# Two heads of layer 1 at a time, on one written-out order

## What was changed

One string, `ORDER1`, writes out the order of all work of layer 1, and TensorE, ScalarE and VectorE each walk it. A step is now a pair of heads with both blocks (`S` scores, `T` turns, `A` values, `P` output projection, `w` a part of the gate, `e` the gate's exponential). Both blocks' scores of one head share a bank, so scores use two banks in place of four; the signal to VectorE comes once for each pair of heads. Turns of both blocks stand back to back, and so do the values; `T` of a pair follows `S` of the next one, and `A` follows `T` of the next one. The fillers rotate through banks 2, 3 and 7 from the first one on. The hidden layer's fillers move between the steps, and the odd halves of v ahead. ScalarE does the exponentials of the second block after its drain of k (for the first and the last pair, at once). The dummy transposes between the layers go from 49 to 59, and eight more run right after the turned input of layer 1.

```diff
-        BUSY = [24, 0, 49]
+        BUSY = [24, 0, 59]
+        BESIDE_XT = 8
...
-        pre1 = [("xT", 0, "act"), ("q", 0, "dve"), ("k", 0, "act")]
-        pre1 += [("v", 2 * part, "dve" if part % 2 else "act") for part in range(3)]
-        pre1 += [("q", 1, "dve")]
-        pre1 += [("hid", i, "act") for i in range(NI)]
-        NPRE1 = len(pre1)
-        pre1 += [("k", 1, "act")]
-        for p in range(2, 6):
-            pre1 += [("q", p, "dve"), ("k", p, "act")] + [("mlp", p - 2, "dve")] * (p - 2 < BLOCKS)
-        pre1 += [("v", 1, "act"), ("v", 3, "dve"), ("q", 6, "dve"), ("k", 6, "act"), ("v", 5, "act"),
-                 ("q", 7, "dve"), ("k", 7, "act"), ("pick", 0, "dve")]
-        nth1, seen1 = {}, {"act": 0, "dve": 0}
-        for n, (kind, c, eng) in enumerate(pre1):
+        ORDER1 = ("xqkvSvvqkh"
+                  "SqkhhTh"
+                  "SqkvTA"
+                  "SqkvTA"
+                  "SqkvTAc"
+                  "SqkmTA"
+                  "SqkmTAe"
+                  "SwTAw"
+                  "wPPPPPwTAPPAP")
+        KINDS1 = {"x": "xT", "q": "q", "k": "k", "v": "v", "h": "hid", "m": "mlp", "c": "pick"}
+        VALUE_PARTS = [0, 2, 4, 1, 3, 5]
+        walk1, fills1, seen1, nth1 = [], [], {"act": 0, "dve": 0}, {}
+        counts1 = dict.fromkeys(ORDER1, 0)
+        for token in ORDER1:
+            at = counts1[token]
+            counts1[token] += 1
+            if token not in KINDS1:
+                walk1.append((token, at))
+                continue
+            kind = KINDS1[token]
+            c = VALUE_PARTS[at] if kind == "v" else at
+            eng = {"xT": "act", "k": "act", "hid": "act", "v": "dve" if c // 2 % 2 else "act"}.get(kind, "dve")
             seen1[eng] += 1
-            nth1[kind, c] = (n, seen1[eng], eng)
+            nth1[kind, c] = (len(fills1), seen1[eng], eng)
+            walk1.append(("fill", len(fills1)))
...
-        BANKS1 = [0, 1, 2, 3, 4, 5, 6, 7, 4, 5, 6]
...
+        FILL_BANKS = (2, 3, 7)
...
-        T_LAG, V_LAG = 3, 4
...
+        def s_ps(b, g):
+            return ps[:, g, KW * b:KW * (b + 1)]
...
+                if kind == "xT":
+                    keep_busy(pe, BESIDE_XT, 4)
...
+            def scores(p):
+                for kind in ("q", "k"):
+                    pe.wait_ge(drained1[nth1[kind, p][2]], nth1[kind, p][1])
+                if p > 0:
+                    pe.wait_ge(s_masked, 2 * BLOCKS * p)
+                for b in range(BLOCKS):
+                    for g in range(2):
+                        rows = slice(HD1 * g, HD1 * (g + 1))
+                        mm = pe.matmul(s_ps(b, g), qT1[rows, p, P * b:P * (b + 1)],
+                                       kT1[rows, p, KX * b:KX * b + KW], start=True, stop=True)
                 mm.then_inc(s_filled, 1)
-            def turn(n):
-                pe.wait_ge(normed, n + 1)
-                if n >= 2:
-                    pe.wait_ge(pT_drained[PT_ENG[n % BLOCKS]], pT_count(n - 2))
-                for g in range(2):
+            def turn(p):
+                for b in range(BLOCKS):
+                    n = BLOCKS * p + b
+                    pe.wait_ge(normed, n + 1)
+                    if p > 0:
+                        pe.wait_ge((pT_drained_dve, pT_drained_act)[b], p)
+                    for g in range(2):
+                        for h in range(2):
+                            first, size = HALVES[b][h]
+                            mm = pe.transpose(ps[0:size, 4 + b, P * (2 * g + h):P * (2 * g + h + 1)],
+                                              p1[:, n % NSLOT, g, first:first + size], ident[:, :])
+                    mm.then_inc(pT_filled, 1)
+            def values(p):
+                if p % (NP1 // 2) == 0:
+                    for part in range(3):
+                        k, count, e = nth1["v", 2 * part + 2 * p // NP1]
+                        pe.wait_ge(drained1[e], count)
+                if p > 0:
+                    pe.wait_ge(out1_drained, p)
+                for b in range(BLOCKS):
+                    n = BLOCKS * p + b
+                    pe.wait_ge((pT_drained_dve, pT_drained_act)[b], p + 1)
                     for h in range(2):
-                        first, size = HALVES[n % BLOCKS][h]
-                        mm = pe.transpose(ps[0:size, 4 + n % 2, P * (2 * g + h):P * (2 * g + h + 1)],
-                                          p1[:, n % NSLOT, g, first:first + size], ident[:, :])
-                mm.then_inc(pT_filled, 1)
-            def values(n):
-                p, b = n // BLOCKS, n % BLOCKS
-                pe.wait_ge(pT_drained[PT_ENG[b]], pT_count(n))
-                if b == 0 and p == NP1 // 2:
-                    for part in range(3):
-                        k, count, e = nth1["v", 2 * part + 1]
-                        pe.wait_ge(drained1[e], count)
-                if b == 0 and p > 0:
-                    pe.wait_ge(out1_drained, p)
-                for h in range(2):
-                    for g in range(2):
-                        mm = pe.matmul(ps[HD1 * g:HD1 * (g + 1), 6, P * b:P * (b + 1)],
-                                       v1[0:HALVES[b][h][1], b + h, P * p + HD1 * g:P * p + HD1 * (g + 1)],
-                                       pT[0:HALVES[b][h][1], n % NPT, P * (2 * g + h):P * (2 * g + h + 1)],
-                                       start=(h == 0), stop=(h == 1))
+                        for g in range(2):
+                            mm = pe.matmul(ps[HD1 * g:HD1 * (g + 1), 6, P * b:P * (b + 1)],
+                                           v1[0:HALVES[b][h][1], b + h, P * p + HD1 * g:P * p + HD1 * (g + 1)],
+                                           pT[0:HALVES[b][h][1], n % NPT, P * (2 * g + h):P * (2 * g + h + 1)],
+                                           start=(h == 0), stop=(h == 1))
...
-            for n in range(NPRE1):
-                if n == FIRST_SCORES:
-                    scores(0)
-                fill1(n)
-            for n in range(STEPS + V_LAG):
-                for m in fillers(n)[:1]:
-                    fill1(m)
-                if n == 1:
-                    pe.wait_ge(act1_drained, before1["act"])
-                    pe.wait_ge(dve1_drained, before1["dve"])
-                if 0 < n < STEPS:
+            for token, n in walk1:
+                if token == "fill":
+                    fill1(n)
+                elif token == "S":
                     scores(n)
-                for m in fillers(n)[1:]:
-                    fill1(m)
-                for p in range(2 * (n - STEPS), min(2 * (n - STEPS + 1), NP1 - 1)):
-                    if p >= 0:
-                        project(p)
-                if 0 <= n - T_LAG < STEPS:
-                    turn(n - T_LAG)
-                if n >= V_LAG:
-                    values(n - V_LAG)
-            project(NP1 - 1)
+                elif token == "T":
+                    turn(n)
+                elif token == "A":
+                    values(n)
+                elif token == "P":
+                    project(n)
...
+            def exponentials(p, b):
+                n = BLOCKS * p + b
+                for g in range(2):
+                    act.wait_ge(s_masked, 2 * n + g + 1)
+                    s = p1[:, n % NSLOT, g, :]
+                    act.activation(s, s, ACT.Exp, scale=-1.0, bias=nmax1[:, n % NSLOT, g:g + 1],
+                                   accum_out=rsum1[:, n % NSLOT, g:g + 1]).then_inc(exped, 1)
+            second_left = None
+            for token, n in walk1:
+                if token == "fill" and fills1[n][2] == "act":
+                    drain1(n)
+                elif token == "S":
+                    exponentials(n, 0)
+                    second_left = n
+                elif token == "T":
+                    dst, frm = drain_pT(act, n, 1)
                     act.activation(dst, frm, ACT.Copy).then_inc(pT_drained_act, 1)
-                if n == GATE_AT:
+                elif token == "e":
                     act.wait_ge(dve1_drained, nth1["mlp", BLOCKS - 1][1])
                     act.activation(ez1, z1, ACT.Exp, scale=-1.0).then_inc(ez1_done, 1)
+                if second_left is not None and (token == "fill" and fills1[n][0] == "k" or token == "S" and n in (0, NP1 - 1)):
+                    exponentials(second_left, 1)
+                    second_left = None
...
+            scored = inverted = 0
+            for token, n in walk1:
+                if token == "fill" and fills1[n][0] == "xT":
+                    make_xk()
+                elif token == "fill" and fills1[n][2] == "dve":
+                    drain1(n)
+                elif token == "S":
+                    if inverted < scored:
+                        reciprocals(inverted)
+                        inverted += 1
+                    mask(n)
+                    scored += 1
+                elif token == "T":
+                    dst, frm = drain_pT(dve, n, 0)
                     dve.tensor_copy(dst, frm).then_inc(pT_drained_dve, 1)
```

(152 more changed lines are left out.)

## The computation

```python
xn = _layernorm(x)
qkv = xn @ w_qkv                                   # 128 -> 3 x 16 x 64
scores = einsum('bhid,bhjd->bhij', q, k) / 8
attn = softmax(where(mask, scores, -inf))
s = einsum('bhij,bhjd->bhid', attn, v) @ w_out
g = silu(relu(xn @ W1 + b1) @ W2 + b2)             # 128 -> 512 -> 128
x = x + s * g
```

## Where the time went without the edit

| what | value |
|---|---|
| time, median of 3 runs | 244.1 us (243.81 to 250.89) |
| profiled execution: time, span of its slowest core (core 3) | 245.4 us, 243.6 us |
| spans of the eight cores | 240.6 to 243.6 us |
| mean granted TensorE clock of core 3 | 0.979 |
| TensorE matmul busy | 217.9 us (89%) |
| VectorE busy | 171.2 us (70%) |
| ScalarE busy | 150.7 us (62%) |
| GpSimd busy | 104.7 us (43%) |

### Profiler output for the unedited kernel

One profiled execution on the slowest core, in us unless ns is written; L12 is line 12 of the kernel. 1 busy time (PEld: TensorE's weight loads), 2 busy tenths in 40 slices (PEclk: granted clock), 3 DMA queues, 4 the chain that ended last, 5 costly groups with the idle time before them and its releaser, 6 DMA issues.

```text
span 243.6 us, 5008 instructions; the slowest of 8 cores (240.6 to 243.6 us)
## 1 busy us (share of the span) xinstructions
PE 217.9 (89%) x1791; PEld 105.6 (43%) x1791; DVE 171.2 (70%) x450; ACT 150.7 (62%) x291; POOL 104.7 (43%) x174
## 2 busy tenths in 40 slices
PE   6389875898999999999999899999889989999994
PEld 6254342322323234243233223557384546555682
DVE  3797654699998699999998997551582355585632
ACT  4339256686777786868986888554522665645720
POOL 5146888999999829920000190030000033222420
PEclk9959999999999999999999999999997999999999
DMA  5941376654000299950003500000000000000000
GB/s 139 178 69 25 99 150 133 107 96 69 3 0 4 44 203 305 214 193 0 3 0 122 141 4 0 4 0 3 0 0 3 0 0 0 0 4 0 4 0 22
DMA packets 11926, 14.26 MB, mean 59 GB/s; under 512 B 2573, under 2 KB 10302, under 8 KB 11390
## 3 DMA queue, kind: packets, MB, share of 16 engines
q1 hardware_dynamic: 10546, 13.05, 23.7%
q10 hardware_dynamic: 1356, 0.90, 1.4%
HBM read 8.21 MB, written 0.40 MB: 35 GB/s over the span
## 4 chain that ended last, share of the span: by engine, by line
PE 68%; DVE 17%; ACT 7%; issue 3%; DMA 3%; SPq 0%; DVEq 0%; ACTq 0%
PE ps L1039 12%; DVE tile_max L1170 10%; PE ps L1027 8%; PE ps L895 7%; PE ps L1521 4%; PE ps L1494 3%; DMA x_sb<-x_in 3%; PE ps L1505 3%; PE ps L1469 3%; PE ps L891 3%; PE ps L975 3%; PE ps L1005 2%; PE ps L985 2%; PE ps L929 2%; PE ps L1463 2%
## 5 line engine op out<-in xcount | busy, mean ns | idle before, releaser
L813 ACT ACTIVATE probs<-ps 128x656 f32<-128x656 f32 x128 | 85.5, 717 | 29.3 <-PE ps L1027 28.5
L1170 DVE TENSOR_REDUCE tile_max<-ps 128x1 f32<-128x512 f32 x140 | 88.5, 685 | 6.8 <-PE ps L895 5.3
L1039 PE MATMUL ps<-probs,arena 128*9 128x328 f32 x512 | 47.5, 442 | 0.4 <-ACT probs L813 0.2
L1436 POOL TENSOR_TENSOR rot_x<-rot_x,rinv 128x408 f32<-128x408 f32 x16 | 13.9, 866 | 56.5 <-DVE rinv L1662 56.4
L1027 PE MATMUL ps<-qop,arena 64*128 64x328 bf16 x256 | 35.4, 305 | 1.4 <-ACT probs L813 1.1
L895 PE MATMUL ps<-arena,qop 64*128 64x512 bf16 x128 | 24.4, 379 | 5.1 <-DVE scan_max L1271 2.2
L1027 PEld LDWEIGHTS ps<-qop,arena 64*128 64x128 bf16 x256 | 11.7, 93 | 30.4 <-ACT probs L813 17.1
L1592 ACT ACTIVATE rot_x<-rot_x,nmax 128x204 f32<-128x204 f32 x32 | 14.6, 457 | 13.2 <-DVE nmax L1656 13.2
L689 POOL TENSOR_TENSOR partsK<-partsK,xqT 128x1024 f32<-128x1024 f32 x3 | 7.0, 2378 | 33.8 <-DMA partsK<-gate_rows 33.8
L895 PEld LDWEIGHTS ps<-arena,qop 64*128 64x128 bf16 x128 | 7.2, 93 | 21.9 <-DVE tile_max L1170 15.7
L1656 DVE CUSTOM_DVE_ANT_0 rot_x<-ps,masks 128x204 f32<-128x204 f32 x32 | 10.6, 368 | 5.9 <-PE ps L1494 4.8
(11 more groups left out here) (214 smaller groups left out, 369.8 us busy)
## 6 DMA issues: line engine op xcount, KB each, us to landing
arena<-partsK SPq DMA_DIRECT2D x42, 64.0 KB, 2.4
wqkv_sb<-wqkv_in SPq DMA_DIRECT2D x1, 1536.0 KB, 10.9
partsK<-gate_rows SPq DMA_DIRECT2D x1, 1536.0 KB, 7.9
w_in<-rot_x SPq DMA_DIRECT2D x2, 528.0 KB, 5.5
x_sb<-keep_in SPq DMA_DIRECT2D x1, 1056.0 KB, 10.8
x_sb<-x_in SPq DMA_DIRECT2D x4, 256.0 KB, 8.2
arena<-ones SPq DMA_DIRECT2D x2, 512.0 KB, 11.8
we_sb<-we_in SPq DMA_DIRECT2D x1, 512.0 KB
```

The lines of the kernel that those rows point to most:

```text
L813: act.activation(probs[:, e % NPROBS, :, :], exp_ps[e % 2], ACT.Exp, scale=SC0).then_inc(probs_ready, 1)
L1039: mm = pe.matmul(av_ps[32 * j:32 * j + SUM, :], vst[:, KPS * kk + i, 2 * p + g, :], probs[:, (2 * s + i) % NPROBS, g, :], start=(kk == 0), ...
L1170: dve.tensor_reduce(to, ring(j), AX.X, ALU.max).then_inc(ring_drained, 1)
L1436: pool.tensor_tensor(p, p, rinv1[:, n % NSLOT, :].unsqueeze(2).broadcast_to([P, 2, KW]), ALU.mult)\
```

## On the chip

The kernel now needs 3.0% less time.

The changed kernel takes 236.5 us (median of four runs, 236.22 to 237.95) against 244.3 us, a ratio of 0.970 with a 95% interval of 0.965 to 0.975: 3% faster, where 2.0 us had been forecast and 7.8 us came. One of the four executions behind the 244.3 us was a slow one, of 250.89 us; without it the median before is 244.1 us and the gain 7.6 us. The profiled execution's spans went from 240.6 to 243.6 us down to 233.1 to 235.7 us.

The account below looks back on a forecast made before the run. Where the change acts, TensorE was taken to set the time, through its work, idle gaps and clock. Gains of 1.4 - 0.5 + 0.4 + 0.7 = 2.0 us gave 242.1 us, range 240.5 to 244.3 us.

Parts of the forecast that it names:

- the switches between groups: TensorE in layer 1: turns cost 0.56 us behind scores, 0.44 us behind a filler; up to eight savings, 0.7 us gained.
- The clock: TensorE around layer 1's turned input: mean granted clock 0.64 from 186 to 190 us; filling the gaps gains 1.4 us.
- The overrun: Dummy transposes around layer 1's turned input: they outlast the two gaps by about 0.2 and 0.3 us, 0.5 us lost.
- The start of the steps: 194 to 198 us: TensorE idles 1.06 us waiting for ScalarE; earlier first scores close part of it, 0.4 us gained.
- The other side: Layer 1's steps: scores handed over once per pair delay exponentials, TensorE waits 0.8 us in each of seven; 247.7 us.

## Looking back

### Why the prediction was wrong

It forecast 242.1 us with a range of 240.5 to 244.3 us; the kernel takes 236.5 us. The main cause of the gain is that TensorE changes its mode 28 times in layer 1 in place of 61. A mode is the part of the array that a group of matmuls uses: all of it (the fillers, which are the projections q, k and v and the gate's matmuls; the turns of the probabilities; the output projections), half of its rows (the scores) or half of its columns (the values). With the same dummy transposes in both, the new order shortens layer 1 on TensorE from 55.9 to 48.8 us, and 6.1 of these 7.1 us are time that the profile counts as busy. Putting a filler back between the two blocks' scores, with no work added, gave 240.5 us; alternating turns and values by block as well gave 241.8 us; putting a filler between the two blocks' turns, which changes no mode, gave 236.2 us.

The step that failed. The prediction said that the change could shorten gaps, the low clock and the switches between groups, which is the right list, and then priced the switches by the turns alone: 0.56 us behind scores against 0.44 us behind a filler, up to eight times, 0.7 us (eight times 0.12 us would be 1.0). It put nothing down for any other group, without a reason. The whole term measured 6.1 us. The turns did give about what was forecast (two in 0.87 us in place of 1.00 us; summed over layer 1, 0.9 us). But almost every other kind of group had paid too. Scores cost 0.55 us for one block and 0.89 us for two, so each further block adds 0.34 us and a group pays 0.21 us once; eight groups fewer give 1.7 us, and the sum over layer 1 fell by 1.6 us. Values cost 0.59 us for one block and 1.03 us for two, so 0.15 us is paid once; eight fewer give 1.2 us. The fillers k and v behind a full-array matmul take 0.55 and 0.86 us, behind scores or values 0.75 to 0.79 and 1.01 to 1.11 us; summed over layer 1, k gives 1.4 us, v 0.5 us, and the gate's matmuls and the output projections with q the remaining 0.5 us. The prices behind a change of mode could be had from the chain of waits of the kernel before, where k took 0.79 us behind scores and 0.75 us behind values, while k behind another filler stands there at full clock only once, near the start, with 0.57 us; the 0.89 and 1.03 us of two blocks only the changed kernel shows. The prediction's premise, that with no matmul removed only the switches of the turns could shorten TensorE's work, left out 5 us.

The Trainium skill bears on this: the page TensorEngine Tiling (Array Packing), under Key Properties, says that changing the tiling mode, and not merely the tile, drains TensorE. The traces agree in that each such change costs 0.12 to 0.25 us; that it is a drain they don't show by itself.

The clock. The prediction expected 1.4 us back from a clock that no longer falls, less 0.5 us for dummies that overrun. The mechanism held, but both sizes were off. Four of the eight cores before had lost 1.7 us to it (57.8 against 56.1 us for the same work), the other four nothing; with the dummies no core loses any. The overrun cost 0.0 us and not 0.5: the first q starts 0.19 us later after the layer norm's last operation, 2.36 in place of 2.17 us, but the first k behind it, which waits for VectorE's copies, starts 2.8 us after it in both. The slowest core before had lost the clock, and its layer 1 took 9.0 us more than that of the slowest core after; but the latter started it 1.1 us later (at 183.68 us in place of 182.54 us), so the spans differ by 7.9 us. With the dummies alone the kernel took 243.35 us, at 0.9965 (0.992 to 1.001) of before.

The start of the steps. It expected 0.4 us less idle time from sending the first scores out earlier, and no more since four exponentials would run ahead of a drain that TensorE needs. These took the 1.9 us it gave them, and TensorE then waits 0.63 us for ScalarE; but elsewhere waits went away, and idle time in layer 1 fell by 1.0 us with the dummies in both kernels. Right in kind, small by 0.6 us.

The other side. The prediction named handing over scores once for each pair of heads as the way to a slower kernel, with TensorE waiting 0.8 us in each of seven steps. In the changed kernel TensorE waits for no other engine from 196 to 230 us. The latency is there, but 4.8 us of TensorE work per pair cover it.

### What to carry to other kernels

When TensorE looks saturated, compare the duration of the same matmul behind different predecessors before calling its busy time a floor: k took 0.55 us behind q and 0.79 us behind scores. Where one loop mixes matmuls on the full array with ones on half of its rows or columns, count the changes of mode and put blocks of equal mode back to back, at about 0.2 us each here; splitting groups within one mode cost nothing (236.2 against 236.5 us).

### What the runs showed of the hardware

The cost of a border can be seen at the load of the weights. Timeline of the changed kernel, core 6: q behind scores, k behind q, v behind k (start, duration, engine, line, operation, count, idle before).

```profile
207.65 0.30 PEld L1450 LDWEIGHTS ps<-arena,wqkv_sb 128*128 128x128 f32 x2 [0.24 <-issue]
207.65 0.70 PE L1450 MATMUL ps<-arena,wqkv_sb 128*128 128x256 f32 x2
...
207.97 0.41 PEld L1454 LDWEIGHTS ps<-arena,wqkv_sb 128*128 128x128 f32 x2
...
208.19 0.71 PE L1454 MATMUL ps<-arena,wqkv_sb 128*128 128x328 f32 x2
...
208.46 0.46 PEld L1460 LDWEIGHTS ps<-wqkv_sb,arena 128*124 128x124 f32 x2
...
208.74 1.02 PE L1460 MATMUL ps<-wqkv_sb,arena 128*124 128x512 f32 x2
```

The weights of k and v begin to load 0.22 and 0.28 us ahead of their matmuls, while the matmul before still runs; those of q, behind the scores, begin with its matmul, after 0.24 us without any load. Whether the lost 0.2 us is this load alone, or a wait for the array to empty too, the runs leave open.

The clock fell on four of eight cores that ran the same instructions with the same gaps of 0.9 and 0.58 us ahead, and stayed on the other four. With the dummies in both gaps it stayed on all eight, in the kernel before (55.92 to 55.95 us for layer 1) as in the changed one (48.8 us). One core's trace is not enough to price it.
